# Negative row maxima turned by VectorE in 32 by 32 blocks, in a two-block transformer on one core

**Trace summary.** One profiled execution on the slowest core, in us unless ns is written; L12 is line 12 of the kernel. 1 busy time (PEld: TensorE's weight loads), 2 busy tenths in 40 slices (PEclk: granted clock), 3 DMA queues, 4 the chain that ended last, 5 costly groups with the idle time before them and its releaser, 6 DMA issues.

```text
span 1141.2 us, 24601 instructions
## 1 busy us (share of the span) xinstructions
PE 1077.1 (94%) x8972; PEld 943.2 (83%) x8972; DVE 787.0 (69%) x2379; ACT 614.0 (54%) x1239; POOL 262.5 (23%) x269
## 2 busy tenths in 40 slices
PE   3869999999999998999998999999999988999998
PEld 3768898988987687899887788888888767988997
DVE  5467888888886566655647778787787755566553
ACT  1146666666665634443433777777777764344431
POOL 5111131221323334223411111211112221121111
PEclk9779999999998999999997999999999988999999
DMA  7656877667671010000058649465574400010001
GB/s 217 102 85 101 121 139 124 116 106 129 150 106 19 7 61 10 10 10 11 14 86 121 87 71 172 63 92 80 78 92 61 58 2 1 20 37 20 19 20 37
DMA packets 50832, 81.52 MB, mean 71 GB/s; under 512 B 8916, under 2 KB 23476, under 8 KB 49620
## 3 DMA queue, kind: packets, MB, share of 16 engines
q1 hardware_dynamic: 50232, 79.16, 40.0%
q10 hardware_dynamic: 480, 0.79, 0.6%
HBM read 22.64 MB, written 8.44 MB: 27 GB/s over the span
## 4 chain that ended last, share of the span: by engine, by line
PE 84%; DVE 5%; DMA 4%; issue 2%; ACT 2%; SPq 2%; ACTq 0%; POOL 0%; POOLq 0%; DVEq 0%
PE g_bank L573 15%; PE st_bank L573 14%; PE o_bank L661 9%; PE o_bank L573 8%; PE s_bank L573 8%; PE s_bank L628 6%; PE st_bank L647 5%; PE st_bank L641 4%; PE s_bank L624 3%; PE st_bank L643 3%; PE g_bank L719 2%; DMA k_stack<-qk_split 2%; SPq L430 1%; PE s_bank L771 1%; PE s_bank L625 1%
## 5 line engine op out<-in xcount | busy, mean ns | idle before, releaser
L860 ACT ACTIVATE probs<-st_bank 128x384 f32<-128x384 f32 (+1 forms) x512 | 274.1, 548 | 146.1 <-PE st_bank L643 82.7
L1154 DVE CUSTOM_DVE_ANT_0 s_bank<-s_bank,tri_wide 128x128 f32<-128x128 f32 (+1 forms) x512 | 170.2, 386 | 35.4 <-PE s_bank L625 34.2
L1160 DVE TENSOR_REDUCE maxima<-s_bank 128x2 f32<-128x512 f32 x256 | 168.3, 684 | 27.9 <-PE s_bank L628 27.3
L952 ACT ACTIVATE probs<-st_bank,cols 128x512 f32<-128x512 f32 x112 | 77.1, 689 | 202.3 <-PE st_bank L573 186.8
L573 PE MATMUL st_bank<-qk_split,q_stack 128*128 128x512 f32 x696 | 168.4, 400 | 4.9 <-ACT probs L952 4.0
L573 PEld LDWEIGHTS st_bank<-qk_split,q_stack 128*128 128x128 f32 x696 | 130.4, 190 | 37.7 <-ACT probs L952 5.4
L573 PE MATMUL g_bank<-xmT,wa 128*128 128x256 f32 x768 | 122.3, 299 | 4.8 <-POOL xmT L1355 4.8
L661 PE MATMUL o_bank<-probs,v_sb 128*32 128x256 f32 (+1 forms) x2048 | 125.7, 364 | 0.0
L628 PE MATMUL s_bank<-k_stack,q_stack 97*128 97x256 f32 x512 | 116.1, 312 | 6.5 <-DMA k_stack<-qk_split 2.7
L1355 POOL TENSOR_TENSOR xmT<-xm_full,xmT 128x512 fp32r<-128x512 f32 x32 | 42.3, 1322 | 321.4 <-ACT xmT L926 321.4
L573 PEld LDWEIGHTS g_bank<-xmT,wa 128*128 128x128 f32 x768 | 105.1, 200 | 5.8 <-issue 5.2
(11 more groups left out here) (121 smaller groups left out, 2143.4 us busy)
## 6 DMA issues: line engine op xcount, KB each, us to landing
q_stack<-qk_split SPq DMA_DIRECT2D x192, 128.0 KB, 4.6
k_stack<-qk_split SPq DMA_DIRECT2D x186, 128.0 KB, 6.1
gate_rows<-gate_dram SPq DMA_DIRECT2D x32, 128.0 KB, 3.4
w_dram<-w_in SPq DMA_DIRECT2D x8, 512.0 KB, 7.1
wm_f32r<-w_dram SPq DMA_DIRECT2D x4, 1024.0 KB, 10.1
out<-x_sb SPq DMA_DIRECT2D x8, 512.0 KB, 2.9
x_sb<-x_in SPq DMA_DIRECT2D x4, 512.0 KB, 7.0
q_stack<-q_stack SPq DMA_DIRECT2D x4, 384.0 KB
```

Source lines behind the costliest of these rows:

```text
L860: activation(probs[:, h % 8, 0:n], st_bank[h % 2][:, 0:n], ACT.Exp, scale=SCALE)\
L952: activation(h_of[b.const > 0][:, m % 2], h_bank(b, m)[:, :], ACT.Gelu, bias=cols[:, cb + m:cb + m + 1]).then_inc(m_gelu, 1)
L1154: last = v.tensor_tensor_reduce(out=bank[:, keys], in0=bank[:, keys], in1=tri_wide[:, T - (i + 1) * P:T], scale=1.0, scalar=LOWEST, op0=AL ...
L1160: v.reduce_max(maxima[:, gb.mod(2), :, slot], bank[:].rearrange("p (i n) -> p i n", n=T), AX.X).then_inc(max_done, 1)
```

**Old kernel.**

- median of three runs: 1145.15 us (1138.78 to 1145.33)
- the profiled execution: 1142.95 us, span 1141.2 us, mean granted clock 0.968
- TensorE busy: 1077.1 us (94%)
- VectorE busy: 787.0 us (69%)
- ScalarE busy: 614.0 us (54%)
- GpSimd busy: 262.5 us (23%)
- the 64 transposes of `negmax` (L689): 13.0 us busy on TensorE
- ScalarE's 32 copies of them (L892): 11.5 us busy, 360 ns each
- transfers `q_stack<-negmaxT` (L442): 64, median 2.1 us from issue to landing

**Computes.**

```python
xm = layernorm(x) * (1 + scale) + shift            # both halves of both blocks
q, k, v = split(xm @ Wqkv)                         # 16 heads of 16
p = softmax(q @ k.T / 4)                           # block 0: causal
x = x + gate * (p @ v @ Wproj + bproj)             # gate only in block 0
x = x + gate * (gelu(xm @ W1 + b1) @ W2 + b2)
```

**Change tried.**

`negmaxT` becomes 128 partitions by two tiles by 32. VectorE turns the whole `negmax` in blocks of 32 by 32 right after computing it, so the values of 32 queries lie in one row of 128 bytes, on the partition that belongs to part, head and group of queries. SyncE then issues four transfers per batch, one for each group of 32 partitions, in pieces of 128 bytes. TensorE's two transposes and ScalarE's copy are gone. In the MLP of block 0, GpSimd's `wa_split` subtraction of 128 by 1024 elements, done twice, moves from the step `t = 3` to `t = 2`.

```diff
-        negmaxT = sb("negmaxT", [32, T], f32r)
+        negmaxT = sb("negmaxT", [P, NT, 32])
...
+        MAX_LOADS = P // 32
...
-                    when(negmaxT_copied, g.count(1, 1))
-                    for e in range(2):
-                        sp.dma_start(q_stack[ROW_MAX + e:ROW_MAX + e + 1, stack_of(g)].bitcast(fp32),
-                                     negmaxT[H * e:H * (e + 1)].bitcast(fp32)).then_inc(max_loaded[g.mod(2)], 16)
+                    when(negmax_turned, g.count(1, 1))
+                    rows = q_stack[ROW_MAX:ROW_MAX + 2, stack_of(g)].bitcast(fp32)\
+                        .rearrange("e s (i b n) -> e s i b n", i=NT, n=32)
+                    for blk in range(P // 32):
+                        sp.dma_start(rows[:, :, :, blk], negmaxT[32 * blk:32 * (blk + 1)])\
+                            .then_inc(max_loaded[g.mod(2)], 16)
...
-                    pe.wait_ge(max_loaded[g.mod(2)], g.half().count(32, 32))
+                    pe.wait_ge(max_loaded[g.mod(2)], g.half().count(MAX_LOADS * 16, MAX_LOADS * 16))
...
-                    if s == SLOT["negmaxT"] and c.within(B):
-                        pe.wait_ge(negmax_ready, gc.count(1, 1))
-                        bank = take(layer, t, "negmaxT")
-                        for i in range(NT):
-                            src = negmax[:, gc.mod(2), i].bitcast(fp32).rearrange("p e s -> p (e s)")
-                            last = transpose(bank[0:32, i * P:(i + 1) * P], src, ident[:])
-                        last.then_inc(negmaxT_ready, 1)
...
-                    if s == SLOT["negmaxT"] and c.within(B):
-                        act.wait_ge(negmaxT_ready, gc.count(1, 1))
-
-                        last_batch = gc - 1
-                        wait(act, max_loaded[last_batch.mod(2)], last_batch.half().count(32, 32)
-                             if c.const + layer else None)
-                        activation(negmaxT[:], g_bank[0][0:32, 0:T], ACT.Copy).then_inc(negmaxT_copied, 1)
...
                 dve.wait_ge(max_done, g.count(H, H))
-                wait(dve, negmaxT_ready, g.count(1, -1))
+                wait(dve, negmax_turned, g.count(1))
...
+                dve.wait_ge(negmax_ready, g.count(1, 1))
+                last_batch = g - 1
+                wait(dve, max_loaded[last_batch.mod(2)],
+                     last_batch.half().count(MAX_LOADS * 16, MAX_LOADS * 16) if g.const else None)
+                v.transpose(negmaxT[:].rearrange("p i n -> p (i n)"),
+                            dst.bitcast(fp32).rearrange("p i e s -> p (i e s)")).then_inc(negmax_turned, 1)
...
-                if layer == 0 and t.const == 3:
+                if layer == 0 and t.const == 2:
                     for f in range(NF):
                         pool.wait_ge(wa_high, 2 + f)
```

More of the change, by code:

```diff
@@ L45 @@
 S_AGO = [next(k for k in range(1, H) if S_BANK[h - k] == S_BANK[h]) for h in range(H)]
-SLOT = {"q": (0, 1), "negmaxT": 1, "k": (3, 5), "v": (6, 7), "oT": (8, 9), "attnT": 11, "xT": 12, "proj": (14, 15)}
+SLOT = {"q": (0, 1), "k": (3, 5), "v": (6, 7), "oT": (8, 9), "attnT": 11, "xT": 12, "proj": (14, 15)}
 PV_SLOT = [(LAG + 5 + GROUP * i) % H for i in range(NG)]
@@ L272, in build @@
         negmax_ready = sem("negmax_ready")
-        negmaxT_ready = sem("negmaxT_ready")
-        negmaxT_copied = sem("negmaxT_copied")
+        negmax_turned = sem("negmax_turned")
         st_ready = sem("st_ready")
@@ L575, in product @@
                 return last
-            USES = [("q", 1, 1, q_lo, 1), ("negmaxT", 0, 3, negmaxT_copied, 1), ("k", 0, 1, k_lo, 1),
+            USES = [("q", 1, 1, q_lo, 1), ("k", 0, 1, k_lo, 1),
                     ("v", 1, 1, v_copied, 1), ("oT0", 0, 4, attn_ready, 2), ("oT1", 1, 4, attn_ready, 2),
```

**Effect.** The kernel now needs 1.1% less time.

| | before | changed |
|---|---|---|
| median of four runs | 1141.97 us (1138.17 to 1145.33) | 1130.40 us (1127.37 to 1133.99) |
| ratio to before | | 0.9887, 95% interval 0.9856 to 0.9918 |
| profiled execution, its span | 1142.95 us, 1141.2 us | 1133.99 us, 1132.2 us |
| TensorE busy | 1077.1 us | 1073.8 us |
| ScalarE busy | 614.0 us | 606.3 us |

What follows compares the result with a forecast made beforehand. The prediction took TensorE, busy in 94% of the span, to bound the kernel. Its terms, 7 + 1.5 + 3 - 1 = 10.5 us off 1145 us, gave 1134 us, range 1124 to 1145.

Steps and rivals of the forecast that it cites:

- The main cause: In each of 32 batch passes, two transposes leave TensorE's path: 0.22 us per pass, 7 us in all.
- The 13.0 us of busy time: Busy time of TensorE's removed transposes; the prediction said it counts ends that overlap and credited 7 us instead.
- GpSimd's weight split: MLP of block 0: started near 437 us instead of 449.55 us, it spares TensorE's 3.25 us idle; credited 3 us.
- GpSimd's next sum: MLP of block 0, after the moved split: the following sum is 3 us late but catches up.
- The shorter way to the stack: Transfers of the maxima: issuing begins about 1.8 us sooner, cutting TensorE's waits; credited 1.5 us.
- The last piece: Last transfer of the maxima to the stack: lands perhaps 0.7 us sooner.
- the four issues: SyncE's transfers per batch: at 0.58 us each, four issues end 1.2 us later than two.
- VectorE's turn: A turn of 64 columns, estimated 0.3 us, just as the next scores arrive; gives back 1 us in all.
- The danger named: 128-byte pieces land late, first transposed score waits 0.8 us every pass, 26 us in all: 1160 us; slower by over 1%: 0.08.

**Why the prediction was right, and where it was not.**

1. The main cause, forecast as 7 us: TensorE bounds the kernel, and two transposes per batch are time on its path. Shown. A steady pass of block 0 fell from 20.19 to 19.97 us and one of block 1 from 20.16 to 19.91 us, and with the two transposes put back as dead work, everything else of the change kept, they were 20.19 and 20.16 us again. Taken over all 32 passes that is 7 us; this total is an extrapolation, since in the profile only 16 passes of the changed kernel have the steady length and the filling passes differ by microseconds from kernel to kernel. With the transposes put back the whole time was 1135.02 us, 0.9903 of before, less of a loss than 7 us over the changed kernel's 0.9887; the noise of the whole times allows either. The 13.0 us of busy time that the page of the profile gives the 64 transposes was rightly not used: pipelined ends overlap, and the start-to-start distance of 0.22 us is what the pass lost.

2. GpSimd's weight split, forecast as 3 us, the idle time of TensorE that its old place caused. The mechanism was right, the term too small: the stretch of the MLP around it fell by 5.07 us (24.94 to 19.87 us), and moving the split alone into the old kernel gave 19.88 us and a ratio of 0.9942. With the whole change but the split left in its old place the stretch was 24.93 us, although the whole time, 0.9889 of before, hardly differed from that of the full change. The idle time of 3.25 us was the part that was counted. The rest came behind it: the granted clock was 0.67 in the 5.2 us after the idle time, and with the split moved it is 1.00 throughout. GpSimd's next sum did start late, by 2.7 us, and the one after it was on time, as forecast.

3. The shorter way to the stack, forecast to save 1.5 us of TensorE's waits. This step failed: the waits were 6.5 us in all before and 7.2 us after. In the steady passes there was no wait to save, though barely: the old transfers landed only 0.1 to 0.17 us before the score that needs them began. The last piece did come sooner, by about 0.35 us where 0.7 us was forecast; this is an estimate, from a landing 5.3 us behind the maxima before, and now a score 5.19 us behind them with 0.24 us to spare. Where TensorE does wait, the four issues took what the sooner start gave. They were counted at 0.58 us each and took 0.68 us, so they lasted 1.55 us longer than the two of before and not 1.2 us. In the last pass of block 0, where the pipeline drains and the wait is bare, the way from the maxima (L1223, now L1211) to the first score that needs them took 372.65 - 368.08 = 4.57 us by TensorE, ScalarE and two issues, and 371.44 - 366.65 = 4.79 us by VectorE and four issues. The new way is 0.22 us longer there.

4. VectorE's turn, 0.3 us estimated and 0.245 us measured, was to give back 1 us. It gave back nothing to be seen: TensorE's waits for the row maxima in its two score loops were 3.5 and 1.9 us before, 2.8 and 2.4 us after, and the kernel with the turn and the transposes as dead work has the passes of before to 0.01 us.

5. The danger named, that the small pieces of 128 bytes land too late, was real but stayed 0.24 us away: with the issues held back by 1.94 us every steady pass of block 0 was 1.70 us longer and the kernel took 1176.2 us, 1.0255 of before. What spares the kernel is that the turn follows the maxima at once, without a slot of TensorE and a copy of ScalarE between.

The main cause of the faster kernel is thus TensorE's 0.22 us per pass (0.25 us in block 1), and the second the 5 us of the moved split. The sum by these is 7 + 5 = 12 us, a ratio of 0.9895 on 1142 us against 0.9887 measured. That the forecast of 10.5 us came so near owes something to luck: the 1.5 us that did not come stood against 1 us of cost that did not come either and 2 us too little for the split. The agreement of the sum is no proof of it: the whole times of the kernels with one part each, 0.9889 and 0.9942 of before, would add up to a larger gain than the 0.9887 of both.

One part stays open. In the profiled execution the pass from the second to the third batch of block 1 took 26.01 us, where before it took 21.87 us. TensorE waited there 4.24 us (before 2.73 us) for the transfers that fill the stack and the mask, and went on at a granted clock of 0.50. With the turn and the late split the pass was 24.72 us and the wait 4.29 us; in the three other kernels the pass took 22.96 to 23.88 us and the wait 2.53 to 3.25 us. So the longest waits are those of the two kernels in which TensorE has no transposes of the maxima and SyncE issues early, which speaks for a part of the change in it. With one profiled execution of each this is not shown.

**What to carry to other kernels.**

Where one engine bounds a steady loop, measure a candidate for removal by the distance between the starts of its neighbours, not by its busy time, and multiply by the passes; a shorter latency of something that arrives in time brings nothing, even if it arrives with only 0.1 us to spare. When work leaves the bounding engine for more and smaller transfers, count the issues (0.68 us each here) against the sooner start, since the room may be as little as 0.24 us. And look for a helper engine whose long instruction stretches another engine's short ones: moved to where the other idles, two instructions of 2.4 us were worth 5 us.

**What the runs showed of the hardware that was not expected.**

VectorE's conversions waited for long instructions of GpSimd to their end, but not for every one, and not all of VectorE's instructions did. Beside GpSimd's weight split in its old place (two instructions of about 2.5 us, from 449.55 and 451.98 us), the conversion and the subtraction in SBUF, 0.42 and 0.69 us alone, took 2.62 and 2.71 us, ending 0.28 and 0.54 us after the GpSimd instruction that they ran beside. Just ahead, in the same kernel, GpSimd's instruction of 1.47 us on only 4 columns held up nothing:

```profile
448.10 1.47 POOL L1329 TENSOR_TENSOR rstd_m<-rstd_m,half_power 128x4 f32<-128x4 f32 x1
448.61 0.42 DVE L1252 CAST k_stack<-probs 128x512 fp32r<-128x512 f32 x1
...
449.68 2.62 DVE L1252 CAST k_stack<-probs 128x512 fp32r<-128x512 f32 x1
```

In its new place the split ran beside an addition that reads PSUM, and that took its usual 0.69 us. "SBUF — State Buffer" of the Trainium skill, section "Who interferes with whom", gives the rule for this: a VectorE instruction in a two-port mode contends with GpSimd for a shared pair of ports, and whoever issues first keeps the pair for its whole instruction while the other is blocked; one with two SBUF inputs contends with a GpSimd instruction that reads SBUF; one with at most one SBUF input outside those modes does not contend. The trace agrees for the weight split, with 2.71 us for the subtraction with two SBUF inputs against 0.69 us for the addition that reads PSUM. For the instruction on 4 columns the measurement differs from that rule, and the measurement decides: the conversion that began 0.51 us into its 1.47 us took its usual 0.42 us.

The same idle time of TensorE does not always cost the same. At the end of block 0's attention it stands idle about 2.5 us before its last projection in every kernel. Below are eight microseconds that begin about 1 us after this idle time ended, first in the changed kernel's profile (404 to 412 us) and then in that of the kernel with the split put back (403 to 411 us), in the columns of the view of stretches:

```profile
404.00:412.00 8.00, 8.00 (x61) 8.00 (x61) 3.74 (x6) 3.76 (x8) 2.59 (x2) 0.85 0.09 26
```

```profile
403.00:411.00 8.00, 8.00 (x71) 8.00 (x70) 4.62 (x6) 3.75 (x8) 2.58 (x2) 1.00 0.22 44
```

Behind 2.49 us of idle time the clock was 0.85 of full speed, behind 2.48 us it was full. Executions of one kernel lie up to 10 us apart, and in the 13 runs of the kernel before the three slowest (1150.34 to 1151.79 us) have a mean granted clock of 0.957 to 0.958, the fastest (1142.52 us) one of 0.968. So such places probably explain part of the spread, and with it why short stretches told the theories apart where whole times could not.
